# Depthwise convolution from the 45th chunk on: diagonal matmuls replaced by products on ScalarE and sums on GpSimd

**Profile.** One profiled execution on the slowest core, in us unless ns is written; L12 is line 12 of the kernel. 1 busy time (PEld: TensorE's weight loads), 2 busy tenths in 40 slices (PEclk: granted clock), 3 DMA queues, 4 the chain that ended last, 5 costly groups with the idle time before them and its releaser, 6 DMA issues. The chain is left out here.

```text
span 2396.4 us, 46031 instructions; the slowest of 8 cores (2378.1 to 2396.4 us)
## 1 busy us (share of the span) xinstructions
PE 2129.4 (89%) x16194; PEld 1213.7 (51%) x16194; DVE 1271.6 (53%) x2270; ACT 908.9 (38%) x1066; POOL 850.5 (35%) x1185
## 2 busy tenths in 40 slices
PE   4998797988888989997748699999999999999998
PEld 1444354544443445444325456666666666666643
DVE  2327375574473627154447674655647374655653
ACT  1445466766633557788415311111111111111100
POOL 3321202110121211253725364554637364554610
PEclk9999999998999999998769899999999999999999
DMA  8413435456224313138465301001010101100001
GB/s 166 91 32 98 106 104 112 136 98 150 79 89 32 78 17 83 8 111 139 133 79 160 119 1 49 27 27 49 27 49 1 49 27 41 36 27 27 27 27 45
DMA packets 94820, 165.31 MB, mean 69 GB/s; under 512 B 17544, under 2 KB 42248, under 8 KB 94600
## 3 DMA queue, kind: packets, MB, share of 16 engines
q1 hardware_dynamic: 90520, 153.87, 26.2%
q0 software_dynamic: 2304, 8.39, 2.2%
q10 hardware_dynamic: 1776, 0.09, 0.0%
HBM read 137.14 MB, written 33.58 MB: 71 GB/s over the span
## 5 line engine op out<-in xcount | busy, mean ns | idle before, releaser
L913 ACT ACTIVATE a_pt<-a_lp,a_cb 128x1024 bf16<-128x1024 f32 (+3 forms) x640 | 614.4, 987 | 371.6 <-PE a_lp L741 200.1
L1518 POOL TENSOR_SCALAR f_dg<-c_idb,h_c 128x128 bf16<-128x128 bf16 x768 | 564.2, 749 | 518.7 <-PE f_hp L1428 474.7
L1469 PE MATMUL f_op<-f_w2q,f_hq 128*128 128x512 fp8e4 x2048 | 490.8, 382 | 19.0 <-DVE f_hq L1615 9.8
L1499 ACT ACTIVATE f_h<-f_hp,h_c 128x512 bf16<-128x512 f32 x240 | 165.1, 688 | 825.5 <-PE f_hp L1428 825.5
L1416 PE MATMUL f_hp<-h_x,h_w 128*128 128x257 bf16 x1920 | 449.6, 276 | 27.4 <-PEq L614 19.3
L1418 PE MATMUL f_hp<-h_x,h_w 128*128 128x257 bf16 x1920 | 450.8, 278 | 0.0
L1547 DVE TENSOR_TENSOR f_h<-f_hp,h_c 128x514 bf16<-128x514 f32 x240 | 166.0, 692 | 380.6 <-PE f_hp L1418 380.6
L1469 PEld LDWEIGHTS f_op<-f_w2q,f_hq 128*128 128x128 bf16 x2048 | 198.8, 98 | 272.4 <-issue 45.9
L784 PE MATMUL a_fp<-h_c,h_w 128*128 128x512 bf16 x1024 | 270.1, 388 | 32.8 <-ACT a_k L923 13.1
L759 PEld LDWEIGHTS a_av<-a_v,a_pt 128*128 128x128 bf16 x4352 | 208.1, 99 | 167.2 <-issue 92.2
L759 PE MATMUL a_av<-a_v,a_pt 128*128 128x65 bf16 x4352 | 246.0, 197 | 38.4 <-DVE a_at L1108 28.9
(11 more groups left out here) (123 smaller groups left out, 1907.1 us busy)
## 6 DMA issues: line engine op xcount, KB each, us to landing
a_ws<-w SPq DMA_DIRECT2D x192, 256.0 KB
a_xf<-x SPq DMA_DIRECT2D x64, 512.0 KB, 4.1
f_wst<-w SPq DMA_DIRECT2D x32, 512.0 KB, 4.7
out<-f_ob SPq DMA_DIRECT2D x32, 512.0 KB, 3.0
h_x<-xq_s SPq DMA_DIRECT2D x8, 1028.0 KB, 7.7
x_s<-a_x SPq DMA_DIRECT2D x32, 256.0 KB, 2.3
xq_s<-a_xt SPq DMA_DIRECT2D x16, 512.0 KB, 10.5
f_x<-x_s SPq DMA_DIRECT2D x32, 256.0 KB, 3.7
```

The source lines that it names most:

```text
L913: act.activation(ptil[:, (st % 4) * 1024:(st % 4 + 1) * 1024].rearrange("p (h q) -> p h q", h=2)[:, :, o:512], Lps[:, (st % 2) * 1024:(st ...
L1469: h = pe.matmul(ops[:, bank * 512:(bank + 1) * 512], hq[:, hc * 512 + v * 128:hc * 512 + (v + 1) * 128], w2q[:, hc * 1024 + oh * 512:hc * ...
L1499: act.activation(Hb2[:, (C % HB2N) * 512:(C % HB2N + 1) * 512], place(C)[0][:, place(C)[1]:place(C)[1] + 512], AF.Silu, bias=cb_t[:, C % 3 ...
L1518: h = gp.tensor_scalar(dgb[:, (C % 3) * 384 + j * 128:(C % 3) * 384 + (j + 1) * 128], ident_bf[:, :], cw_t[:, j * 32 + hc:j * 32 + hc + 1] ...
```

**Old kernel.**

- time, median of 3 runs: 2398.92 us (2392.15 to 2403.18)
- the profiled execution: 2397.9 us; span of its slowest core 2396.4 us
- granted TensorE clock, mean: 0.963 of full speed
- busy, share of the span: TensorE 89%, VectorE 53%, ScalarE 38%, GpSimd 35%
- the three diagonal matmuls of a chunk (L1428): 720 of them in one place, mean 381 ns
- silu (L1499): 240 of them, mean 688 ns
- diagonal builds on GpSimd (L1518): 768 of them, 564.2 us busy, mean 749 ns
- running maximum and minimum, a pass each for every two chunks (L1564, L1565): from 1900 to 2034 us 14 of each, mean 683 and 731 ns

**Task.**

```python
def bit_linear(x, w):                  # x rounded to 8 bits by row, w to -1, 0, 1
    return einsum('bsd,hd->bsh', act_quant(x), weight_quant(w))

h = bit_linear(x, w1)                                    # 1024 -> 4096
h = depthwise_conv1d(h, conv_w, conv_b)                  # 3 taps, padding 1
h = silu(h)
return bit_linear(h, w2)                                 # 4096 -> 1024
```

**Patch.** From chunk 44 (`OFF`) on there are no diagonals. ScalarE multiplies the evicted chunk by each of the three taps, shifted by one column each, into float32 buffers in SBUF; GpSimd adds the three, in two additions; ScalarE applies silu to the sum. The buffers for the products lie where the weights of w2 were staged (`wst`). TensorE then waits for the eviction of the chunk before the last instead of for silu. The ring and the lag of the second product grow from 38 to 40 chunks, and maximum, scale and quantisation come two steps later.

```diff
@@ -1276,8 +1276,10 @@
 
     NTL = nseq * NCT
     NG = NTL * 32
-    LAG = 38
-    HB2N = 38
+    LAG = 40
+    HB2N = 40
+
+    OFF = 44
 
     w2_unit_step = [2 + (i * 40) // 32 for i in range(32)]
 
@@ -1301,6 +1303,9 @@
     S2b = fsb("f_s2", [128, 512], F32)
     sm = fsb("f_sm", [128, 16], F32)
     g2c = fsb("f_g2", [128, 8], F32)
+
+    taps = wst[:, 0:3072]
+    Hbx = wst[:, 3072:4096].bitcast(BF16)
     hps = es_f.enter_context(nc.psum_tensor("f_hp", [128, 2048], F32))
     ops = es_f.enter_context(nc.psum_tensor("f_op", [128, 2048], F32))
 
@@ -1315,6 +1320,9 @@
     dg_ready = sem("dg_ready")
     conv_ps = sem("conv_ps")
     silu_out = sem("silu_out")
+    tap_out = sem("tap_out")
+    tap_half = sem("tap_half")
+    tap_sum = sem("tap_sum")
     mx_acc = sem("mx_acc")
     mx_ready = sem("mx_ready")
     mx_ps = sem("mx_ps")
@@ -1333,6 +1341,15 @@
         if G < 32 and G % 4 >= 2:
             return ops, (G % 2) * 1024
         return hps, (G % 2) * 1024
+
+    def chunk(G):
+
+        if G < OFF or G % 4 < 2:
+            return Hbq, (G % 2) * 514
+        return Hbx, (G % 2) * 514
+
+    def tap(C, j):
+        return taps[:, (C % 2) * 1536 + j * 512:(C % 2) * 1536 + (j + 1) * 512]
 
     with nc.Block() as block:
         @block.sync
@@ -1386,11 +1403,11 @@
                         load_unit(u + 4)
                 if hc == 5 and T + 1 < NTL:
                     load_tile(T + 1)
-                P = (G - 46) // 16
-                if G >= 46 and (G - 46) % 16 == 0 and P < 2 * NTL:
+                P = (G - 48) // 16
+                if G >= 48 and (G - 48) % 16 == 0 and P < 2 * NTL:
                     load_x2(P)
-                P = (G - 54) // 16
-                if G >= 54 and (G - 54) % 16 == 0 and P < 2 * NTL:
+                P = (G - 56) // 16
+                if G >= 56 and (G - 56) % 16 == 0 and P < 2 * NTL:
                     store_out(P)
             sync.wait_ge(out_stored[0], 32 * NTL)
             sync.wait_ge(out_stored[1], 32 * NTL)
@@ -1403,13 +1420,15 @@
                 xo = (T % 2) * 4112
                 if hc == 0:
                     pe.wait_ge(xt_loaded[T % 2], 16 * (T // 2 + 1))
-                if G >= 34:
+                if G >= OFF + 2:
+                    pe.wait_ge(h_ready, G - 1)
+                elif G >= 34:
                     pe.wait_ge(silu_out, G - 1)
                 elif G >= 4:
                     pe.wait_ge(silu_out, G - 3)
-                if hc == 3 and T >= 1:
+                if hc == 5 and T >= 1:
                     pe.wait_ge(mx_used, T)
-                if hc == 4 and T >= 1:
+                if hc == 6 and T >= 1:
                     pe.wait_ge(s2_ready, T)
                 for fc in range(8):
                     wsl = w1q[:, hc * 1024 + fc * 128:hc * 1024 + (fc + 1) * 128]
@@ -1434,6 +1453,7 @@
             def max_turn(T, par):
                 po = par * 1024 + 512
                 pe.wait_ge(mx_ready, T + 1)
+                pe.wait_ge(h_ready, min(32 * T + 36, NG))
                 for b in range(4):
                     h = pe.transpose(hps[:, po + b * 128:po + (b + 1) * 128],
                                      hsc[:, b * 128:(b + 1) * 128], ident_f32[:, :])
@@ -1442,6 +1462,7 @@
             def spread_s2(T, par):
                 po = par * 1024 + 512
                 pe.wait_ge(s2_diag, T + 1)
+                pe.wait_ge(h_ready, min(32 * T + 37, NG))
                 for b in range(4):
                     h = pe.matmul(hps[:, po + b * 128:po + (b + 1) * 128], ones_sq[:, :],
                                   hsc[:, 512 + b * 128:512 + (b + 1) * 128],
@@ -1476,11 +1497,11 @@
                 T, hc = divmod(G, 32)
                 if G < NG:
                     w1_chunk(G)
-                if 1 <= G <= NG:
+                if 1 <= G <= OFF:
                     conv(G - 1)
-                if hc == 2 and 1 <= T <= NTL:
+                if hc == 4 and 1 <= T <= NTL:
                     max_turn(T - 1, (G - 1) % 2)
-                if hc == 3 and 1 <= T <= NTL:
+                if hc == 5 and 1 <= T <= NTL:
                     spread_s2(T - 1, (G - 1) % 2)
                 if G >= LAG:
                     w2_unit(G - LAG)
@@ -1492,19 +1513,37 @@
                 sl = wst[:, (u % 4) * 1024:(u % 4 + 1) * 1024]
                 act.activation(sl, sl, AF.Identity, scale=sw[:, 1:2], bias=magic_bc[:, 0:1]).then_inc(wu_scaled, 1)
 
+            def products(C):
+                buf, o = chunk(C)
+                act.wait_ge(h_ready, C + 1)
+                if C < OFF + 2:
+                    act.wait_ge(wu_ready, 32)
+                else:
+                    act.wait_ge(silu_out, C - 1)
+                for j in range(3):
+                    act.mul(tap(C, j), buf[:, o + j:o + j + 512],
+                            cw_t[:, j * 32 + C % 32:j * 32 + C % 32 + 1]).then_inc(tap_out, 1)
+
             def silu(C):
-                act.wait_ge(conv_ps, C + 1)
+                if C < OFF:
+                    act.wait_ge(conv_ps, C + 1)
+                else:
+                    act.wait_ge(tap_sum, C - OFF + 1)
                 if C >= HB2N:
                     act.wait_ge(hs_ready, (C - HB2N) // 2 + 1)
                 act.activation(Hb2[:, (C % HB2N) * 512:(C % HB2N + 1) * 512],
-                               place(C)[0][:, place(C)[1]:place(C)[1] + 512],
+                               place(C)[0][:, place(C)[1]:place(C)[1] + 512] if C < OFF else tap(C, 0),
                                AF.Silu, bias=cb_t[:, C % 32:C % 32 + 1]).then_inc(silu_out, 1)
 
             act.wait_ge(fc_loaded, 48)
             act.wait_ge(magic_set, 1)
-            for G in range(NG + 1):
-                if G >= 1:
+            for G in range(NG + 2):
+                if OFF <= G - 1 < NG:
+                    products(G - 1)
+                if 1 <= G <= OFF:
                     silu(G - 1)
+                elif G >= OFF + 2:
+                    silu(G - 2)
                 for u in w2_units_of(G):
                     scale_unit(u)
 
@@ -1520,12 +1559,21 @@
                                          ALU.mult, ALU.mult)
                 h.then_inc(dg_ready, 1)
 
+            def tap_sums(C):
+                gp.wait_ge(tap_out, 3 * (C - OFF) + 2)
+                gp.tensor_tensor(tap(C, 0), tap(C, 0), tap(C, 1), ALU.add).then_inc(tap_half, 1)
+                gp.wait_ge(tap_out, 3 * (C - OFF) + 3)
+                gp.wait_ge(tap_half, C - OFF + 1)
+                gp.tensor_tensor(tap(C, 0), tap(C, 0), tap(C, 2), ALU.add).then_inc(tap_sum, 1)
+
             gp.wait_ge(cw_scaled, 1)
             dg_build(0)
             dg_build(1)
             for G in range(NG):
-                if G + 2 < NG:
+                if G + 2 < OFF:
                     dg_build(G + 2)
+                if G >= OFF:
+                    tap_sums(G)
 
         @block.vector
         def _(ve):
@@ -1542,10 +1590,15 @@
                 ve.wait_ge(w1_ps, G + 1)
                 if hc == 0:
                     ve.wait_ge(g1_loaded[T % 2], 16 * (T // 2 + 1))
-                if G >= 2:
+                if 2 <= G < OFF + 2:
                     ve.wait_ge(conv_ps, G - 1)
+                elif OFF <= G < OFF + 4:
+                    ve.wait_ge(wu_ready, 32)
+                elif G >= OFF + 4:
+                    ve.wait_ge(tap_out, 3 * (G - 3 - OFF))
+                buf, o = chunk(G)
                 ve.tensor_mul(
-                    Hbq[:, (G % 2) * 514:(G % 2) * 514 + 514].rearrange("p (b c) -> p b c", b=2),
+                    buf[:, o:o + 514].rearrange("p (b c) -> p b c", b=2),
                     bass.AP(place(G)[0][:, :].tensor, place(G)[1], [[2048, 128], [512, 2], [1, 257]]),
                     G1t[:, (T % 2) * 514:(T % 2 + 1) * 514].rearrange(
                         "p (b c) -> p b c", b=2)).then_inc(h_ready, 1)
@@ -1637,24 +1690,24 @@
             ve.tensor_scalar(cw_t[:, :], cw_t[:, :], mw[:, 0:1], None, ALU.mult).then_inc(cw_scaled, 1)
             for G in range(NG + LAG + 1):
                 T, hc = divmod(G, 32)
-                P = (G - 54) // 16
-                if G >= 54 and (G - 54) % 16 == 0 and P < 2 * NTL:
+                P = (G - 56) // 16
+                if G >= 56 and (G - 56) % 16 == 0 and P < 2 * NTL:
                     finals(P)
                 if G < NG:
                     h_evict(G)
                 for u in w2_units_of(G):
                     round_unit(u)
-                q = 16 * (T - 1) + hc - 5
-                quant = T >= 1 and 5 <= hc < 21 and T <= NTL
+                q = 16 * (T - 1) + hc - 7
+                quant = T >= 1 and 7 <= hc < 23 and T <= NTL
                 if quant:
                     quant_scale(q)
-                if hc % 2 == 1 and hc != 3 and G >= 5 and G <= NG + 1:
-                    max_pair(G - 3)
-                if hc == 1 and 1 <= T <= NTL:
+                if hc % 2 == 1 and hc != 5 and G >= 7 and G <= NG + 3:
+                    max_pair(G - 5)
+                if hc == 3 and 1 <= T <= NTL:
```

(4 more changed lines are left out.)

**Effect.** Slower: a run takes 3.6% more time than it did.

| | before | after |
|---|---|---|
| median time, us | 2401.05 | 2488.95 |
| ratio to before | | 1.036, interval 1.032 to 1.040 |
| span of the slowest core in the profile, us | 2396.4 | 2485.8 |
| mean granted TensorE clock of that core | 0.963 | 0.943 |

The kernel is slower by 3.6%, where 17 us less had been predicted. The medians differ by 88 us; one of the four times behind the second (2599 us) is from a slow state, in which one die ran at a lower clock, and the ratio, which leaves it out, stands for 86 us.

What follows compares the result with a forecast made beforehand. It took the stage from the 45th chunk as TensorE-bound, with GpSimd and VectorE conflicting in quantising chunks: 68 us off over 105 chunks, 51 us on over 107, 17 us less in all; 2382 us, between 2325 and 2430 us.

Steps and rivals of the forecast that it cites:

- the right conflict: In quantising chunks, GpSimd's additions and VectorE's operations on SBUF get in each other's way: about 4.65 us a chunk, 0.48 over before.
- saves 0.65 us for each chunk outside the quantising steps: In the 105 chunks where VectorE does not quantise, the TensorE saving of 0.65 us stands: 68 us off.
- The 0.48 us that it put on for each quantising chunk: In the 107 chunks where VectorE quantises, about 4.65 us a chunk, 0.48 over before: 51 us on.
- The term that was mis-sized: the addition: GpSimd's two additions of 512 columns a chunk, taken at 1.04 us each from its two-input operation in the attention part.
- the prediction's own rule: For a quantising pair: 5.2 us of VectorE operations on SBUF and GpSimd's 4.2 us exclude each other; 8.8 to 9.8 us.
- No discount: A quantising pair was to need 8.8 to 9.8 us, about 4.65 us a chunk, where before it took 8.34.
- The prediction's strongest other side: Each addition waits out a whole VectorE operation; quantising chunks take 5.0 us, the kernel 2422 us; slower by over 0.5%: 0.27.
- ScalarE's three more passes: ScalarE gets three passes of about 0.69 us each beside its own 0.69: 2.8 us of a 3.52 us chunk, fits.
- The later schedule: Two more chunks of lag were to move only second products to the tail.

**Why the prediction was wrong.**

The prediction named the right conflict, sized it too small, and left out a stage. It said that taking the diagonal products off TensorE saves 0.65 us for each chunk outside the quantising steps, that VectorE and GpSimd exclude each other in the quantising steps, and that the two nearly cancel: 2382 us, 17 less than before. The kernel took 2489 us, 88 more. Two steps failed. The 0.48 us that it put on for each quantising chunk were 0.94, because the additions are longer than assumed and get no discount. And the steps that open a tile, for which it had no term of their own, lost 6.8 us a tile where its two kinds of chunk would have gained 1.6.

**The main cause.** GpSimd's two float32 additions of a chunk and VectorE's operations on SBUF make each other wait, and in the quantising steps the two engines have no time left for that. With the additions left out, so that the convolution is incomplete, and ScalarE's three products kept, the kernel took 2304 us: the additions cost 185 us, more than twice the loss. With one of the two left out it took 2311 us, so that nearly all of the cost, 178 us, is the second. By the starts of the evictions in the two traces, 125 us of it lie in the steps in which pairs of chunks are quantised and 50 in the steps that open a tile.

A pair of quantising chunks (one with maximum and minimum, one without) takes 7.64 us by its loop over TensorE, and where it takes longer it comes near the sum of what both engines do on SBUF. VectorE's part is 5.05 us: in the kernel before, it is 3.73 us from the start of the eviction to the end of the rounding in a chunk with maximum and minimum and 2.70 us in one without, less 0.69 us for each eviction. The steady pair is the one whose lines were read; the mean is over the 35 pairs of five full tiles (in the change, those from 1503 to 2251 us):

| kernel | additions in a pair | sum on SBUF, us | steady pair, us | mean pair, us | time, us |
|---|---|---|---|---|---|
| no additions | 0 | 5.05 | 7.64 | 7.64 | 2304 |
| one addition a chunk | 2 x 1.27 | 7.6 | 7.64 | 7.64 | 2311 |
| second product two chunks later | 4 x 1.27 | 10.1 | 9.82 | 10.28 | 2437 |
| additions in bf16 | 4 x 1.15 | 9.65 | 9.71 | 10.08 | 2465 |
| the change | 4 x 1.27 | 10.1 | 10.17 | 10.23 | 2489 |

Where the sum exceeds the loop, the steady pairs agree with it within some 3%, the means within 5%. The sum is a measure and no law: in three of these five tiles of the change every second light chunk (the one without maximum and minimum) is set not by it but by a slow TensorE, as said below.

The Trainium skill says of this, in "SBUF — State Buffer", section "Who interferes with whom", that a VectorE instruction with two SBUF inputs, or in a two-port mode, contends with a GpSimd instruction that reads SBUF, and that the later one is blocked in full; one with at most one SBUF input and outside those modes is not. The traces agree: scaling and minimum with two inputs in SBUF, and the rounding, stretch by 0.39 to 1.07 us behind an addition; the eviction, with one operand in PSUM, stays at 0.69.

**The term that was mis-sized: the addition.** The prediction put it at 1.04 us, read from another operation of GpSimd, the squares of the attention part, which are bf16 and read the same buffer twice. Alone it takes 1.27 us. With that, the prediction's own rule gives 5.05 + 5.08 = 10.1 us a pair, 5.07 a chunk; it had 4.65, measured were 5.12 on average. The 0.47 us between 4.65 and 5.12 are 50 us over 107 chunks. The Trainium skill has a figure, in "GPSIMD Engine Reference", section "3.1 Elementwise — side-by-side cycle accounting": 4497 ns for a float32 addition of 2048 columns. A quarter of it, 1.12 us, is an estimate from that page; the 1.27 us of the trace decides.

**No discount.** The prediction let a pair take 8.8 to 9.8 us and went by the middle, 9.3 us, a little under its own full sum of 9.4. The lower end needs additions that run beside VectorE's operations. In the changed kernel's steady pair the three waits in the chunk with maximum and minimum, 0.39 + 1.07 + 1.06 = 2.52 us, are the whole 2.53 us between 10.17 and the 7.64 us without additions. The prediction's strongest other side, a bad hand-over with 5.0 us a chunk and 2422 us in all, came near the pairs and was still 67 us short of the time.

**The step that was missing: the opening of a tile.** The prediction knew only quantising and quiet chunks. The mean of the same five tiles, read from the starts of the evictions (32 steps: 14 paired steps, 12 quiet ones, and the 6 in which maximum, scale, first quantisation and final additions come):

| stretch of a tile | before, us | changed, us | without additions, us | change predicted | change measured |
|---|---|---|---|---|---|
| 6 opening steps | 27.7 | 34.5 | 26.3 | -1.6 | +6.8 |
| 14 paired steps | 58.4 | 71.6 | 53.5 | +6.7 | +13.2 |
| 12 quiet steps | 50.3 | 43.5 | 43.1 | -7.8 | -6.8 |
| tile | 136.4 | 149.6 | 123.0 | -2.7 | +13.2 |

(Sums may be 0.1 off through rounding. The predicted column counts 0.48 us more for a quantising step, of which the opening has two, and 0.65 us less for another.) Over some 6.6 tiles 13.2 us are 87 us. Of the 15.9 us by which the prediction misses a tile, the opening has 8.4, the paired steps 6.5 and the quiet steps 1.0, so the stage that it did not look at is the larger part. There the maximum, the minimum and their joining wait for additions one behind the other, and TensorE stands still.

**TensorE's clock, a follower.** After such waits TensorE can run slowly. Its timeline and clock (PEclk, the third number from the end, in shares of full speed) in two places of one opening:

```profile
1810.25 3.33 PE L1490 MATMUL f_op<-f_w2q,f_hq 128*128 128x512 fp8e4 x8
...
1830.81 4.27 PE L1490 MATMUL f_op<-f_w2q,f_hq 128*128 128x512 fp8e4 x8 [3.96 <-DVE f_ob L1681]
```

```profile
1810.00:1815.00 5.00, 5.00 (x26) 2.73 (x25) 4.02 (x8) 2.56 (x4) 2.53 (x2) 0.68 0.00 0
1830.00:1835.00 5.00, 3.97 (x9) 1.19 (x10) 4.82 (x7) 1.62 (x3) 0.14 (x1) 0.52 0.56 207
```

The same eight matmuls take 1.89 us elsewhere, and 3.33 and 4.27 us here after waits of 3.2 and 4.0 us; the granted clock of the 5 us around the second is 0.52, near the lower level of 1.2 GHz. The paired steps have it too: in the light chunk near 1874 us, behind a wait of 2.47 us, they take 2.71 us, and the chunk 5.74 instead of 4.09. A wait does not always bring it: behind 2.96 us at 2002 us the eight matmuls took 1.89 us. Over the five tiles the mean granted clock was 0.87 in the opening and 0.95 in the paired steps, against 0.98 and 1.00 without additions, and for the same matmuls TensorE was busy 3.0 and 3.3 us longer. From that, the clock's part is an estimate of up to some 6.5 of the 26.6 us that the additions cost in a tile. No run took it by itself.

**What was right.** Quiet chunks went from 4.17 to 3.53 us. ScalarE's three more passes fit: without the additions it had the same load and the kernel was 4% faster than before. The later schedule costs nothing: alone it gave 0.998 of the time before.

**A limit behind the limit.** Even without additions the pair takes 7.64 us and not the 7.05 us of TensorE's work. TensorE uses the values that VectorE has just rounded, and the next quantisation stands behind the eviction of what TensorE does after that: 3.55 us on VectorE and 4.09 us for the way over TensorE. With the second product and the final additions two chunks later, and both additions kept, the kernel took 2437 us. This loop is then open, and still a steady pair takes 9.82 us. Most of those 52 us lie in the opening steps (33) and the quiet steps (12) and not in the pairs (8); how much is the later product and how much the moved final additions stays open, for one run moved both.

**What to carry to other kernels.**

Before work is moved to GpSimd, add for each stage what GpSimd and VectorE do on SBUF, apart from VectorE operations with at most one operand there and in no fast mode, as if they were one engine; the paired stage took within 5% of that sum here once it passed the other limits, and it is not the average over the kernel that counts. Up to the slack of the stage GpSimd's work was nearly free here (about 7 us for 212 additions); behind it two more additions, 2.54 us, made the steady pair 2.53 us longer (178 us in all for the next 212, the opening of a tile and the clock included). Look at the short stages, too: the six opening steps of a tile were the larger part of the miss. Take the length of the moved operation from the same type, operands and size, or leave room for it: 4 x 0.23 us in a pair of chunks are 49 us over 107 chunks.

**What was not expected of the hardware.**

- A float32 addition of 512 columns on GpSimd takes 1.27 us and one in bf16 1.15 us, while a bf16 square of the same size in this kernel takes 1.04 us.
- Two engines that exclude each other lose little at the hand-over: in steady pairs sums of 9.65 and 10.1 us became 9.71 and 10.17 us, and 9.82 us where the loop over TensorE was open.
- A step of VectorE that waits for GpSimd shows as a longer operation, not as idle time, so the busy share rises (53 to 58%) while the work is the same; the same number of instructions with a higher mean is the sign of it.
- A wait of TensorE can cost more than its own length, because here the granted clock often fell behind one: 15558 matmuls kept TensorE busy for 2000 us without the additions and for 2046 us with them.
